# Cross-attention with a mixture of experts: rope of the first unit in two halves, first scores ahead of the values, statistics of batch 1 moved forward

**Profiler page.** One profiled execution on the slowest core, in us unless ns is written; L12 is line 12 of the kernel. 1 busy time (PEld: TensorE's weight loads), 2 busy tenths in 40 slices (PEclk: granted clock), 3 DMA queues, 4 the chain that ended last, 5 costly groups with the idle time before them and its releaser, 6 DMA issues.

```text
span 303.5 us, 6278 instructions
## 1 busy us (share of the span) xinstructions
PE 278.3 (92%) x2522; PEld 213.3 (70%) x2522; DVE 256.8 (85%) x379; ACT 157.2 (52%) x225; POOL 173.8 (57%) x94
## 2 busy tenths in 40 slices
PE   5789894699999899999999999998899899979995
PEld 5667573567777687867778786776677489757883
DVE  5887999996979999899899998699988895884543
ACT  2646472336356654444665344545534464648882
POOL 2305765454472677376276739627673674769782
PEclk9999999589999999999999999999999999999999
DMA  6970000000000000032000000000000000000101
GB/s 204 349 243 3 0 2 0 0 3 0 2 2 0 2 0 3 0 140 71 3 0 3 2 0 2 2 0 2 1 2 0 2 0 0 3 1 0 37 0 35
DMA packets 7612, 8.51 MB, mean 28 GB/s; under 512 B 912, under 2 KB 6432, under 8 KB 7328
## 3 DMA queue, kind: packets, MB, share of 16 engines
q1 hardware_dynamic: 7584, 8.12, 8.5%
HBM read 7.59 MB, written 0.52 MB: 27 GB/s over the span
## 4 chain that ended last, share of the span: by engine, by line
PE 56%; DVE 18%; POOL 11%; issue 8%; ACT 3%; DMA 1%; POOLq 1%; DVEq 0%; ACTq 0%
PE ps L438 15%; PE ps L457 15%; POOL w_split L1245 9%; PE ps L383 6%; PE ps L384 5%; PE ps L385 5%; PE ps L492 4%; DVE e_buf L945 2%; PE ps L471 2%; DVE xT_all L893 2%; DVE stats L882 1%; POOL rstd L1197 1%; ACT e_buf L731 1%; DVE cT_all L893 1%; PE ps L389 1%
## 5 line engine op out<-in xcount | busy, mean ns | idle before, releaser
L1205 POOL TENSOR_TENSOR half_sum<-e_buf 128x1024 f32<-128x1024 f32 x32 | 81.6, 2551 | 82.4 <-DVE e_buf L945 82.4
L731 ACT ACTIVATE e_buf<-ps 128x1024 f32<-128x1024 f32 x64 | 64.0, 1028 | 73.0 <-PE ps L438 73.0
L438 PE MATMUL ps<-q_sb,k_rot 32*128 32x256 f32 x1024 | 64.3, 387 | 2.6 <-ACT e_buf L731 2.6
L945 DVE TENSOR_SCALAR e_buf<-e_buf 128x1024 f32<-128x1024 f32 x64 | 52.9, 856 | 10.5 <-ACT e_buf L731 10.3
L457 PE MATMUL ps<-e_buf,v_sb 128*64 128x256 f32 x512 | 59.0, 382 | 2.1 <-DVE e_buf L945 2.1
L438 PEld LDWEIGHTS ps<-q_sb,k_rot 32*128 32x128 f32 x1024 | 49.5, 184 | 14.6 <-issue 10.2
L457 PEld LDWEIGHTS ps<-e_buf,v_sb 128*64 128x64 f32 x512 | 35.7, 137 | 23.6 <-issue 6.2
L1245 POOL TENSOR_TENSOR w_split<-e_buf,w_split 128x512 fp32r<-128x512 f32 x31 | 40.1, 1305 | 13.1 <-ACT w_split L844 9.8
L1210 POOL TENSOR_TENSOR key_sum<-half_sum 128x1024 f32<-128x1024 f32 x16 | 38.9, 2432 | 1.3
L1144 DVE TENSOR_TENSOR e_buf<-e_buf,ps 128x512 f32<-128x512 f32 x32 | 21.4, 685 | 14.7 <-ACT e_buf L838 12.3
L844 ACT CAST w_split<-e_buf 128x512 fp32r<-128x512 f32 x32 | 19.7, 614 | 12.5 <-DVE e_buf L1144 12.5
(11 more groups left out here) (119 smaller groups left out, 512.4 us busy)
## 6 DMA issues: line engine op xcount, KB each, us to landing
w_ffn_raw<-w_t SPq DMA_DIRECT2D x2, 1024.0 KB, 5.1
cT_all<-ctx_in SPq DMA_DIRECT2D x1, 768.0 KB, 8.3
e_buf<-wk SPq DMA_DIRECT2D x1, 512.0 KB, 4.1
e_buf<-wq SPq DMA_DIRECT2D x1, 512.0 KB, 5.1
e_buf<-wv SPq DMA_DIRECT2D x1, 512.0 KB, 6.3
o_sb<-consts SPq DMA_DIRECT2D x1, 512.0 KB
wo_sb<-wo SPq DMA_DIRECT2D x1, 512.0 KB
cT_all<-consts SPq DMA_DIRECT2D x1, 512.0 KB, 3.5
```

Of the source, the lines that this page charges most:

```text
L438: ins = mm(bank(h)[:, (kt % 2) * NQ:(kt % 2 + 1) * NQ], k_rot[rows, n % 2, half, kt * P:(kt + 1) * P], q_sb[rows, n % 2, half, :], start=( ...
L731: nc.scalar.activation(e_at(n, r)[:, 2 * i:2 * i + 2, :, :].rearrange("p h k q -> p (h k q)"), flat(ps[i][:, :, :]), ACT.Exp, scale=SCALE) ...
L945: v.tensor_scalar(e, e, E_MIN, E_MAX, ALU.max, ALU.min).then_inc(clip_done, 1)
L1205: nc.gpsimd.tensor_tensor(half_sum[:, r, :, :], e[:, :, 0, :], e[:, :, 1, :], ALU.add).then_inc(half_done, 1)
```

**Starting point.**

| what | value |
|---|---|
| median of 3 runs | 305.72 us (305.33 to 306.23) |
| profiled execution | 305.3 us, its span 303.5 us |
| PE busy | 278.3 us (92% of the span) |
| DVE busy | 256.8 us (85%) |
| POOL busy | 173.8 us (57%) |
| ACT busy | 157.2 us (52%) |
| chain that ended last | PE 56%, DVE 18%, POOL 11%, issue 8%, ACT 3% |

**Task.**

```python
def _L0_xattn_ref(latents, context, cos, sin, ...):
    lat = layer_norm(latents, ln_lat_g, ln_lat_b)
    ctx = layer_norm(context, ln_ctx_g, ln_ctx_b)
    q = (lat @ Wq).reshape(b, n, HEADS, DHEAD).transpose(0, 2, 1, 3)
    k, v = jnp.split(ctx @ Wkv, 2, axis=-1)      # then by heads, as q
    k = apply_rope(k, cos[None, None], sin[None, None])
    attn = jnp.einsum('bhnd,bhsd->bhns', q, k) * scale
    attn = jnp.clip(attn, -11.0, 11.0)
    attn = jax.nn.softmax(attn, axis=-1)
    out = jnp.einsum('bhns,bhsd->bhnd', attn, v)
    return out.transpose(0, 2, 1, 3).reshape(b, n, INNER) @ Wo + bo

x = x + _L0_xattn_ref(_layernorm(x), ctx_1024, ...)
x = x + _L0_ffn_ref(_layernorm(x), ...)          # eight experts, top two
```

**Modification.** The two halves of the first unit's values go to banks 4 and 5 instead of 2 and 3. TensorE issues them, the keys of unit 1 and the queries of unit 1 behind the first round of scores of unit 0, and this round waits for the rope of the first 256 keys only. ScalarE moves the values out behind the exponentials of that round. VectorE applies the rope of unit 0 in two halves of the keys, and takes the statistics of batch 1 (and of the other latents) between the ropes of units 0 and 1, where they stood behind the clips of unit 0's first round.

```diff
@@ -243,7 +243,7 @@
 
 
         PV_B, SUM_B, KEY_P, QUERY_B, VALUE_B = 4, 5, 3, 4, (6, 7)
-        FIRST_QUERY_B, FIRST_VALUE_B = (5, 4), (2, 3)
+        FIRST_QUERY_B, FIRST_VALUE_B = (5, 4), (4, 5)
         TURN_B = (4, 5, 5, 4, 4)
         SPREAD_B, SPREAD_LAST_B = (5, 5, 5, 5), (5, 2, 3, 5)
         COMB_B, UP_B, RESULT_B, TURNED_B = (1, 4), (6, 7), (0, 5), (2, 2, 3)
@@ -284,6 +284,7 @@
         k_taken = sem("k_taken")
         k_turned = sem("k_turned")
         rope_done = sem("rope_done")
+        rope0_half = sem("rope0_half")
         q_filled = sem("q_filled")
         q_done = sem("q_done")
         v_filled = sem("v_filled")
@@ -426,10 +427,13 @@
 
             def scores(n, r):
                 if r == 0:
-                    pe.wait_ge(rope_done, n + 1)
+                    if n == 0:
+                        pe.wait_ge(rope0_half, 1)
+                    else:
+                        pe.wait_ge(rope_done, n + 1)
                     pe.wait_ge(q_done, n + 1)
-                    if n == 0:
-                        pe.wait_ge(v_done, 2)
+                elif n == 0:
+                    pe.wait_ge(rope_done, 1)
                 after(pe, exp_done, 4 * n + 2 * r)
                 for kt in range(2 * r, 2 * r + 2):
                     for half in range(2):
@@ -529,10 +533,13 @@
 
             def slot(n):
                 b, s = divmod(n, G)
-                if n == 0:
-                    keys(1)
                 scores(n, 0)
                 if n == 0:
+                    pe.wait_ge(wv_lo_done, 1)
+                    values(0, 0, FIRST_VALUE_B)
+                    values(0, 1, FIRST_VALUE_B)
+                    keys(1)
+                    pe.wait_ge(v_done, 1)
                     queries(1, FIRST_QUERY_B[1])
                 if n:
                     weigh(n - 1)
@@ -592,9 +599,6 @@
             keys(0)
             pe.wait_ge(w_lo_done, 3)
             queries(0, FIRST_QUERY_B[0])
-            pe.wait_ge(wv_lo_done, 1)
-            values(0, 0, FIRST_VALUE_B)
-            values(0, 1, FIRST_VALUE_B)
             for n in range(UNITS):
                 slot(n)
 
@@ -770,6 +774,8 @@
                 if n == CLEAR_UNIT:
                     combT_clear()
                 if n == 0:
+                    values_out(0, 0, FIRST_VALUE_B)
+                    values_out(0, 1, FIRST_VALUE_B)
                     queries_out(1, FIRST_QUERY_B[1])
                 if n == UNITS - 2:
                     route(0, 1)
@@ -823,8 +829,6 @@
             weight_hi(1)
             weight_hi(2)
             queries_out(0, FIRST_QUERY_B[0])
-            values_out(0, 0, FIRST_VALUE_B)
-            values_out(0, 1, FIRST_VALUE_B)
             for n in range(UNITS):
                 slot(n)
 
@@ -1060,10 +1064,6 @@
                 clip(n, 0, 1)
                 if n in SPLIT_UNIT:
                     split(b + 1)
-                if n == 0:
-                    dve.wait_ge(in_more, 32)
-                    norm_stats([x_all[:, t, :] for t in range(QT, TT)], x_slot(QT), twice=True).then_inc(var_done, 1)
-                    norm_stats([c_rows[:, t, :] for t in range(KT, 2 * KT)], c_slot(KT)).then_inc(var_done, 1)
                 if s == 3 and b:
                     residual(b - 1)
                 if n == ROUTE_UNIT[2]:
@@ -1122,9 +1122,29 @@
             split(0, context_first=True)
             weight_lo(1)
             dve.wait_ge(in_rope, 32)
-            rotate_cos(0)
-            rotate_sin(0)
-            rotate_sum(0)
+            for r in range(2):
+                cols = slice(r * NK // 2, (r + 1) * NK // 2)
+                at, sin = k_rot[:, 0, :, cols], rope_s[:, :, cols]
+                if r == 0:
+                    dve.wait_ge(k_filled, 1)
+                cos_op = v.tensor_tensor(at, ps[KEY_P][:, :, cols], cos_sb[:, cols].unsqueeze(1).to_broadcast([P, 2, NK // 2]),
+                                         ALU.mult)
+                sin_op = v.tensor_tensor(sin, ps[KEY_P][:, :, cols], sin_sb[:, cols].unsqueeze(1).to_broadcast([P, 2, NK // 2]),
+                                         ALU.mult)
+                if r == 0:
+                    chain.put(cos_op)
+                    chain.link(sin_op)
+                else:
+                    cos_op.then_inc(k_cos, 1)
+                    sin_op.then_inc(k_taken, 1)
+                    dve.wait_ge(k_cos, 1)
+                    dve.wait_ge(k_taken, 1)
+                chain.put(v.tensor_tensor(k_rot[:, 0, 0, cols], k_rot[:, 0, 0, cols], rope_s[:, 1, cols], ALU.subtract))
+                v.tensor_tensor(k_rot[:, 0, 1, cols], k_rot[:, 0, 1, cols], rope_s[:, 0, cols],
+                                ALU.add).then_inc(rope_done if r else rope0_half, 1)
+            dve.wait_ge(in_more, 32)
+            norm_stats([x_all[:, t, :] for t in range(QT, TT)], x_slot(QT), twice=True).then_inc(var_done, 1)
+            norm_stats([c_rows[:, t, :] for t in range(KT, 2 * KT)], c_slot(KT)).then_inc(var_done, 1)
             for n in range(UNITS):
                 slot(n)
```

**Outcome.** Change in run time: -0.4%.

The changed kernel took 304.07 us (median of 22 runs, 302.46 to 305.89); the kernel before took 305.40 us in 22 runs beside it (305.04 to 306.29). The ratio is 0.996, 95% interval 0.9947 to 0.9974: 1.3 us faster, where 2.3 had been forecast. The profiled execution has a span of 302.1 us (303.5 before) with PE busy for 278.9 us and DVE for 256.6 us.

A forecast was written before the change was run, and what follows sets the result against it. Where the change acts, the prediction took TensorE to be short of work because keys, exponentials and clips come late. Gains of 1.1 + 1.27 - 0.1, about 2.3 us, gave 303.4 us, range 302.2 to 304.9.

The forecast's parts named there:

- the waits ahead of the second scores and of the second half of the weighing go: TensorE in the fill: its idle 1.15 us for exponentials and 1.27 us for a clip vanish, gaining 1.1 and 1.27 us.
- the 2.3 us of the sum: Total gain forecast in the fill: 1.1 + 1.27 - 0.1, the last for values of unit 1, about 2.3 us.
- VectorE's rope of unit 2: VectorE after the fill: this rope was expected to be ahead by about 2.3 us or more.
- half a rope ends near 14.8 us: Fill: half of unit 0's 3.75 us rope, with some overhead, lets the first scores start near 14.8 instead of 17.60 us.
- the delayed rope of unit 1 does no harm: VectorE: this rope moves from 17.71 to about 20.3 us; values of unit 1 lose only about 0.1 us.
- The forecast's way to a slower time: Rope of unit 1 meets GpSimd's power, stretches 2 to 3 us; time near 306.8 us; slower given 0.07.
- the lead lasts to the end: Behind the fill: nothing is reordered and TensorE is busy 278.3 of 303.5 us, so the 2.3 us should last.

**Why the time fell by little more than half of what was forecast.**

The forecast was 303.4 us, 2.3 us less than before. Measured were 304.07 us, 1.33 us less than the kernel before took beside it.

**The main cause of the measured outcome.** The statistics of batch 1, moved on VectorE into a place where it had stood still, make the kernel faster, and TensorE's low clock then takes about half of the gain. Before, VectorE waited 1.23 us for the keys of unit 1 and 1.85 us for GpSimd's power. With the statistics moved alone, and TensorE's clock held up by idle matmuls (their results nothing reads) around the values of unit 3, the kernel took 301.14 us against 304.10 us for the kernel before with the same idle matmuls: 2.96 us. The other part, the early scores on half a rope, added nothing to that: with both parts and the clock held up it took 301.50 us. That is 2.60 us less than 304.10; without idle matmuls the whole change brought 305.40 to 304.07 us, 1.33 us.

**Forecast: the waits ahead of the second scores and of the second half of the weighing go, 1.1 and 1.27 us.** Both went from the trace, and the lead at the first scores of unit 3 was 2.14 us in the profiled executions, near the 2.3 us of the sum. VectorE's rope of unit 2, expected to be ahead by as much or more, began 2.22 us earlier (30.38 against 32.60 us). But the terms were sized wrongly. The early scores were to bring 1.1 us on TensorE; they brought TensorE 0.55 us at the second scores (21.67 to 21.12), and at the end none: with the clock held up and the statistics moved in both, the early scores made VectorE's normalising behind the clips of unit 1 0.37 us later and the first scores of unit 3 0.24 us later. With the statistics put back and the early scores kept, the kernel took 308.57 us, 3.3 us slower than before; with the early scores taken out and the statistics kept, it took 302.87 us. The statistics, booked at 1.27 us by TensorE's wait, brought 2.96 us with the clock held up, near the 3.08 us by which VectorE had stood still. That the sum of 2.3 us came near the lead of 2.14 us is therefore luck: one term was too large and the other too small.

**Forecast: half a rope ends near 14.8 us.** It ended at about 15.4 us. One subtraction of 128x256 took 0.96 instead of 0.42 us, as GpSimd was subtracting weights until 14.78 us. The four pieces twice took 4.69 us instead of 3.75, and behind them the statistics began 0.72 us later than behind a whole rope (17.22 against 16.50 us, with the clock held up at unit 3 in both).

**Forecast: the delayed rope of unit 1 does no harm.** This held: it ran beside GpSimd's power and was not stretched (1.22 and 1.21 us), and the power was over before the normalising asked for it. The forecast's way to a slower time did not come.

**Forecast: the lead lasts to the end.** This is the step that failed and made the gain smaller than forecast: the sum held no loss to the granted clock. In the profiled executions the lead fell from 2.14 to 1.40 us at the first scores of unit 3: the granted clock came back to its upper level at 62.3 us, where before it had come back at 62.7, while the work was there 2.1 us sooner, so 32 matmuls took 2.68 us of the chain instead of 1.94. This size belongs to these two executions: in the profiled one with 14 idle matmuls in the fill only, the clock came back at 60.0 us, just ahead of these scores (60.25 us), which took 2.01 us, and its span was 2.6 us below that of the kernel before. In addition the change lengthened TensorE's standstill in the fill from 1.26 to 2.03 us. Ten of 22 runs took 304.9 us or more, eight of them with a mean clock of 0.976; with 14 idle matmuls in that standstill six of six runs took 302.64 to 304.05 us at 0.981 or more. That the clock falls behind such a standstill was seen in profiled executions of two kernels with one part of the change each (0.72 from 14 to 20 us), not in one of the changed kernel itself.

**What stays open.** Without idle matmuls the statistics alone beat the whole change by 1.2 us (302.87 against 304.07 us), with them by 0.36 us. The likely reason is when the clock is low, which these few profiled executions don't settle. Two of the ten runs of the changed kernel at 304.9 us or more had a mean clock of 0.982, as the others have, and no trace shows what made them late.

**What to carry to other kernels.**

Look first for the engine whose order sets the next stage, here VectorE, and count the holes in its own timeline; a wait of TensorE that these holes cause shows only part of what they are worth. Starting a consumer earlier by cutting its producer into halves costs that producer time (0.94 us here, 0.54 of it against GpSimd), which is lost if the producer's engine is the one that everything waits for. And where TensorE stands still for microseconds, a lead won ahead of it can be eaten by the low clock behind it: try cheap matmuls in the standstill before judging the change (28 and 32 of them around the values of unit 3 brought 304.07 down to 301.50 us here).

**What the hardware showed.**

The granted clock fell in the middle of work: in the changed kernel 12 matmuls of the values ran one behind the other from 50.90 us, most of them 0.12 us apart, the last three 0.21 or 0.22 us, since the fall came at 52.0 us, after a standstill of 3.65 us that was already over. So the fall came 1.1 us into the work that followed the standstill.

VectorE and GpSimd hold each other up. A subtraction of VectorE with both inputs in SBUF took 0.96 instead of 0.42 us, and two normalisings 2.66 us against 0.59 us in the kernel with the statistics moved alone, where GpSimd stood still. In the traces of three more kernels with the split rope the subtraction took 0.73 to 0.90 us. The Trainium skill, page "SBUF — State Buffer", section "SBUF: two separate sides", says that the two share a pair of ports, and that a VectorE instruction with two inputs in SBUF beside a GpSimd one that reads SBUF, or a VectorE one in a mode that uses both ports, has to wait for the other when that started first, until its instruction is over. The traces agree: the subtraction ended 0.30 us behind the end of GpSimd's, and the normalisings 0.34 us behind the end of the half sum.
